# Transformer block on 8 cores: a paced queue of weight loads, and the last group's turned scores moved ahead of the third group's exponential

### What does this kernel compute?

```python
x = x + tanh(g_xattn[0]) * xattn0(layernorm(x), ctx)   # 16 heads of 16, 375 context keys + 112 own keys, softmax
x = x + tanh(g_ffn[0])   * moe(layernorm(x))           # shared SwiGLU (2 x 128) + 16 experts of 128, top 4 by sigmoid gate
x = x + tanh(g_xattn[1]) * depool(layernorm(x), ctx, lens)  # rmsnorm, W_in, scan over patches, gathered by a cumulative count
x = x + tanh(g_ffn[1])   * bitnet(layernorm(x))        # ternary weights W1, W2 (256 x 1024), 8-bit activations, gelu
```

### What does the change do?

The loads of SyncE behind the projection weights are held back by waits on earlier loads, so that about three are in flight. Each pair of experts comes in two loads (up weights, down weights), w1 and w2 in two halves each. The last group's turned scores stand behind the shift of that group, ahead of the third group's exponential; they wait for the second group's sums to leave bank 5, and their fillers write bank 7. The count of patch ends goes to bank 2 between the fillers behind the last scores; ScalarE's Relu of it comes before the third exponential, and the exponential of the distances right behind that one. With `WARM_S = 3` there are four fillers there in place of three.

```diff
@@ -34,7 +34,8 @@
 NE, TOPK, HID = 16, 4, 128
 NB = (NE + 2) // 2
 H4 = 4 * D
-WB = 2 * 2 * 2 * HID + 2 * D
+UPS = 2 * 2 * 2 * HID
+WB = UPS + 2 * D
 LN_EPS = 1e-5
 LOGP = -0.001
 DT = -math.log(-math.expm1(LOGP))
@@ -182,9 +183,10 @@
         hf = sb("hf", [128, H4])
         hqT = sb("hqT", [128, 8 * T], BF16)
 
-        in_x, in_cst, in_cst2, in_wv, in_k, in_v, in_proj, in_win, in_w1, in_w2, in_rows, in_lens, in_pat, in_gate, in_one = (
-            sem("in_" + n) for n in "x cst cst2 wv k v proj win w1 w2 rows lens pat gate one".split())
+        in_x, in_cst, in_cst2, in_wv, in_k, in_v, in_proj, in_win, in_rows, in_lens, in_pat, in_gate, in_one = (
+            sem("in_" + n) for n in "x cst cst2 wv k v proj win rows lens pat gate one".split())
         in_qk = [sem(f"in_qk{i}") for i in range(2)]
+        in_w1, in_w2, in_down = ([sem(f"in_{n}_{i}") for i in range(k)] for n, k in (("w1", 2), ("w2", 2), ("down", NB)))
         in_ffn = [sem(f"in_ffn{i}") for i in range(NB)]
         y_out = sem("y_out")
         names = ("sq_act xc mean_dve root xT_pe xT_out q_pe k_pe v_pe v_own q_dve q_act k_act pads wp_zero v_pad nm_zero pv_act "
@@ -232,15 +234,48 @@
             for j in range(GH):
                 sp.dma_start(wproj[STRIP * j:STRIP * j + DH, :, :], wproj_in[j]).then_inc(in_proj, 16)
             sp.dma_start(wproj[DH:DH + 1, 0, :], bproj_in).then_inc(in_proj, 16)
-            for b in range(NB):
-                sp.dma_start(ffn[:, b, :], ffn_in[b]).then_inc(in_ffn[b], 16)
-                if b == 0:
-                    sp.dma_start(gate[:, :, :], gate_in).then_inc(in_gate, 16)
-                    sp.dma_start(win[:, :], win_in).then_inc(in_win, 16)
-                    sp.dma_start(rows[0:T, :], rows_in.broadcast_to([T, R_N])).then_inc(in_rows, 16)
-                if b == 2:
-                    sp.dma_start(w1[:, :], w1_in).then_inc(in_w1, 16)
-                    sp.dma_start(w2[:, :], w2_in).then_inc(in_w2, 16)
+            def ups(b):
+                sp.dma_start(ffn[:, b, 0:UPS], ffn_in[b, :, 0:UPS]).then_inc(in_ffn[b], 16)
+
+            def downs(b):
+                sp.dma_start(ffn[:, b, UPS:], ffn_in[b, :, UPS:]).then_inc(in_down[b], 16)
+
+            sp.wait_ge(in_v, 16)
+            ups(0)
+            sp.wait_ge(in_cst2, 16)
+            downs(0)
+            sp.wait_ge(in_proj, 80)
+            sp.dma_start(gate[:, :, :], gate_in).then_inc(in_gate, 16)
+            sp.dma_start(win[:, :], win_in).then_inc(in_win, 16)
+            sp.wait_ge(in_ffn[0], 16)
+            sp.dma_start(rows[0:T, :], rows_in.broadcast_to([T, R_N])).then_inc(in_rows, 16)
+            sp.wait_ge(in_down[0], 16)
+            ups(1)
+            sp.wait_ge(in_win, 16)
+            downs(1)
+            sp.wait_ge(in_rows, 16)
+            ups(2)
+            sp.wait_ge(in_ffn[1], 16)
+            downs(2)
+            sp.wait_ge(in_down[1], 16)
+            sp.dma_start(w1[:, 0:H4], w1_in[:, 0:H4]).then_inc(in_w1[0], 16)
+            sp.wait_ge(in_ffn[2], 16)
+            sp.dma_start(w1[:, H4:], w1_in[:, H4:]).then_inc(in_w1[1], 16)
+            sp.wait_ge(in_down[2], 16)
+            sp.dma_start(w2[:, 0:H4], w2_in[:, 0:H4]).then_inc(in_w2[0], 16)
+            sp.wait_ge(in_w1[0], 16)
+            sp.dma_start(w2[:, H4:], w2_in[:, H4:]).then_inc(in_w2[1], 16)
+            sp.wait_ge(in_w1[1], 16)
+            ups(3)
+            downs(3)
+            sp.wait_ge(in_w2[0], 16)
+            ups(4)
+            downs(4)
+            sp.wait_ge(in_w2[1], 16)
+            for b in range(5, NB):
+                sp.wait_ge(in_ffn[b - 2], 16)
+                ups(b)
+                downs(b)
             sp.wait_ge(s["y_dve"], 1)
             sp.dma_start(out, xs[0:T, :]).then_inc(y_out, 16)
             sp.wait_ge(y_out, 16)
@@ -380,17 +415,17 @@
             exp(1)
             act.wait_ge(s["ends_pool"], 1)
             a.activation(ends[0:T, 1, :], ends[0:T, 0, :], ACT.Copy, accum_out=bound[0:T, 0:1]).then_inc(s["ends_act"], 1)
+            act.wait_ge(s["cnt_pe"], 1)
+            a.activation(wdep[0:T, 0, :], bank(2)[0:T, 0:T], ACT.Relu, bias=neg1[0:T, :]).then_inc(s["dist_act"], 1)
             exp(2)
-            act.wait_ge(s["cnt_pe"], 1)
-            a.activation(wdep[0:T, 0, :], bank(3)[0:T, 0:T], ACT.Relu, bias=neg1[0:T, :]).then_inc(s["dist_act"], 1)
+            act.wait_ge(s["dist_pool"], 1)
+            a.activation(wdep[0:T, 3, :], wdep[0:T, 1, :], ACT.Exp, scale=-DT).then_inc(s["e_act"], 1)
             act.wait_ge(s["st_pe"], NG)
             act.wait_ge(s["av_pe"], NG - 2)
             for half in range(2):
                 cols = slice(half * 2 * T, (half + 1) * 2 * T)
                 a.activation(probsT[0:CH, 1, :, cols], PS[0:CH, 4:8, cols], ACT.Exp, scale=DH ** -0.5)\
                     .then_inc(s["exp_act"], 1)
-            act.wait_ge(s["dist_pool"], 1)
-            a.activation(wdep[0:T, 3, :], wdep[0:T, 1, :], ACT.Exp, scale=-DT).then_inc(s["e_act"], 1)
             act.wait_ge(in_win, 16)
             for k in range(2):
                 at = slice(k * D, (k + 1) * D)
@@ -400,7 +435,7 @@
 
             def weights_abs(k, half):
 
-                act.wait_ge((in_w1, in_w2)[k], 16)
+                act.wait_ge((in_w1, in_w2)[k][half], 16)
                 at = slice(half * H4, (half + 1) * H4)
                 a.activation((w1q, w2q)[k][:, at], (w1, w2)[k][:, at], ACT.Abs, accum_out=wabs[:, half, k:k + 1])\
                     .then_inc(s["abs_act"], 1)
@@ -595,24 +630,26 @@
             pe.wait_ge(in_cst2, 16)
             denominators(3, 0, 1)
             scores(3)
-            keep_warm(WARM_S, 2)
+            keep_warm(WARM_S - 1, 2)
+            pe.wait_ge(s["bound_pool"], 1)
+            mm(bank(2)[0:T, 0:T], bound[0:T, 1:2].broadcast_to([T, T]), tri, start=True, stop=True)\
+                .then_inc(s["cnt_pe"], 1)
+            keep_warm(WARM_S - 1, 1)
             pe.wait_ge(s["rec_dve"], 1)
+            pe.wait_ge(s["dist_act"], 1)
             scores_t(2)
             pe.wait_ge(s["max_dve"], 7)
             values(1, 5)
             nm_t(3)
+            keep_warm(WARM_SHIFT3, 7)
+            pe.wait_ge(s["sums_dve"], 2)
+            scores_t(3)
             pe.wait_ge(s["exp_act"], 3)
             denominators(1, 1, 2)
-            pe.wait_ge(s["bound_pool"], 1)
-            mm(bank(3)[0:T, 0:T], bound[0:T, 1:2].broadcast_to([T, T]), tri, start=True, stop=True)\
-                .then_inc(s["cnt_pe"], 1)
-            keep_warm(WARM_SHIFT3, 2)
-            scores_t(3)
             values(2, 0)
             pe.wait_ge(s["exp_act"], 4)
             last_denominators((0, 1))
             denominators(1, 2, 3)
-            pe.wait_ge(s["dist_act"], 1)
             last_values((0, 1))
             pe.wait_ge(s["exp_act"], 5)
             last_denominators((2, 3))
@@ -657,6 +694,7 @@
                 last.then_inc(s["up_pe"], 1)
 
             def down(b):
+                pe.wait_ge(in_down[b], 16)
                 pe.wait_ge(s["h_dve"], b + 1)
                 if b == 1:
                     pe.wait_ge(s["dep_dve"], 1)
```

### What did one profiled run look like?

How to read it: one execution, slowest core, us unless ns; L and a number is a source line. 1 busy time by engine, 2 the same in 40 slices (tenths; PEclk the granted TensorE clock), 3 DMA queues, 4 the chain that set the end, 5 groups by cost and what they waited for, 6 DMA issues and landing times.

```text
span 88.8 us, 1960 instructions; the slowest of 8 cores (84.7 to 88.8 us)
## 1 busy us (share of the span) xinstructions
PE 74.7 (84%) x669; PEld 52.7 (59%) x669; DVE 49.3 (56%) x121; ACT 36.3 (41%) x61; POOL 16.1 (18%) x38
## 2 busy tenths in 40 slices
PE   1979999798965928999499999999999979899450
PEld 0326696246354716967169989999999625243330
DVE  3532193797772501634262777963575577778750
ACT  0530532816307299970002245659446730223020
POOL 6336471048520500000500000000000003400000
PEclk9999999999999995559999999999999999999997
DMA  0999999999999999999950000000000000000001
GB/s 5 200 162 175 310 259 230 341 258 243 381 413 330 333 326 301 311 356 315 368 227 24 0 0 0 0 0 0 7 0 0 4 0 4 0 0 0 0 0 52
DMA packets 3855, 13.18 MB, mean 148 GB/s; under 512 B 645, under 2 KB 1510, under 8 KB 3590
## 3 DMA queue, kind: packets, MB, share of 16 engines
q1 hardware_dynamic: 3558, 12.73, 48.1%
q10 hardware_dynamic: 288, 0.33, 1.3%
HBM read 12.95 MB, written 0.11 MB: 147 GB/s over the span
## 4 chain that ended last, share of the span: by engine, by line
PE 63%; DVE 13%; issue 10%; ACT 4%; DMA 3%; POOL 3%; DVEq 1%; POOLq 0%; ACTq 0%
PE banks L655 18%; PE banks L666 8%; PE banks L551 5%; PE banks L487 5%; PE banks L471 4%; PE banks L503 4%; DMA xs<-x 3%; PE banks L544 3%; PE banks L513 3%; DVE xs L857 2%; ACT probsT L352 2%; PE banks L538 2%; PE banks L528 2%; PE banks L520 2%; DVE nm L758 1%
## 5 line engine op out<-in xcount | busy, mean ns | idle before, releaser
L551 PE MATMUL banks<-onesb 128*128 128x512 bf16 x67 | 18.9, 414 | 2.4 <-POOL keys L267 1.9
L655 PEld LDWEIGHTS banks<-xT,ffn_sb 128*128 128x128 f32 x144 | 17.4, 192 | 1.1 <-issue 0.6
L655 PE MATMUL banks<-xT,ffn_sb 128*128 128x112 f32 x144 | 17.5, 275 | 0.1
L551 PEld LDWEIGHTS banks<-onesb 128*128 128x128 bf16 x67 | 6.7, 104 | 10.6 <-issue 6.2
L758 DVE TENSOR_REDUCE nm<-banks 112x2 f32<-112x974 f32 x8 | 9.0, 1169 | 2.8 <-PE banks L487 2.8
L426 ACT ACTIVATE silu<-banks 128x224 f32<-128x224 f32 x9 | 3.2, 358 | 17.8 <-PE banks L655 17.7
L666 PE MATMUL banks<-ffn_sb,hT 128*112 128x256 f32 x36 | 9.4, 383 | 0.3 <-issue 0.2
L857 DVE SCALAR_TENSOR_TENSOR xs<-banks,gsg,xs 112x256 f32<-112x256 f32 x16 | 7.7, 481 | 0.9
L352 ACT ACTIVATE probsT<-banks 125x1792 f32<-125x1792 f32 x3 | 5.0, 1666 | 7.3 <-PE banks L503 7.3
L836 DVE TENSOR_TENSOR hT<-banks,silu 128x224 f32<-128x224 f32 x9 | 3.5, 390 | 6.9 <-ACT silu L426 6.8
L666 PEld LDWEIGHTS banks<-ffn_sb,hT 128*112 128x112 f32 x36 | 5.7, 177 | 1.6 <-issue 0.9
(11 more groups left out here) (160 smaller groups left out, 102.7 us busy)
## 6 DMA issues: line engine op xcount, KB each, us to landing
ffn_sb<-ffn SPq DMA_DIRECT2D x9, 768.0 KB, 23.9
w_sb<-w SPq DMA_DIRECT2D x2, 1024.0 KB, 18.6
rows_sb<-rows SPq DMA_DIRECT2D x1, 784.0 KB, 11.1
vraw<-vctx SPq DMA_DIRECT2D x1, 384.0 KB, 6.6
keys<-kctx SPq DMA_DIRECT2D x4, 93.8 KB, 5.0
win_sb<-win SPq DMA_DIRECT2D x1, 257.0 KB, 8.7
wqk_sb<-wqk ACTq DMA_DIRECT2D x1, 256.0 KB, 4.3
wqk_sb<-wqk SPq DMA_DIRECT2D x1, 256.0 KB, 5.1
```

The lines of the kernel that those rows point to most:

```text
L551: mm(bank(to), onesb[:, 0:128], onesb[:, :], start=True, stop=True)
L655: last = mm(bank(b % 3)[:, i * T:(i + 1) * T], ffn[:, b, at:at + HID], xT[:, k * T:(k + 1) * T], start=k == 0, stop=k == 1)
```

### How long did it take before?

| | before |
|---|---|
| time, median of 2 runs | 90.43 us (90.2 to 90.66) |
| profiled execution, its own time | 90.39 us |
| its span, slowest core (core 3) | 88.8 us |
| mean granted clock of core 3 | 0.955 |
| core 5: span, mean granted clock | 85.9 us, 0.985 |
| spans of the 8 cores | 84.7 to 88.8 us |
| expert weights: loads issued, median time to land | 10.3 to 19.7 us, 23.9 us |
| expert weights: first read | 45.3 us |
| DMA engines, busy share from 2 to 44 us | over 0.9 |
| TensorE matmul busy | 74.7 us, 84% |
| VectorE, ScalarE, GpSimd busy | 49.3, 36.3, 16.1 us |
| share of the chain that ended last | PE 63%, DVE 13%, issue 10%, ACT 4%, DMA 3%, POOL 3% |

### What did the forecast say?

TensorE was taken to set the end between 24 and 45 us: 85.9 - 1.1 = 84.8, plus 1.6, gives 86.4 us if no core drops its clock, near 89 if one does; weighed to 87.0 us, range 85.0 to 89.8.

### Did it help?

New time over old: 0.974, so faster.

The changed kernel took 89.17 us in the median of 11 runs (87.97 to 91.68), the kernel before 90.84 us in the median of 10 (89.34 to 92.44). The ratio of changed to before is 0.974, with a 95% interval of 0.965 to 0.983: the changed kernel is faster, by about 2.6%, and the interval just leaves open whether it is over 2%. This ratio, like the other one given with an interval, compares only executions that lie within 1.5% of their kernel's fastest and in which neither die lagged behind the other, so it is not the ratio of the two medians (0.982). The profiled execution took 88.27 us.

A forecast was written before the change was run, and what follows sets the result against it.

The forecast's parts named there:

- one core that still drops: Any of the eight cores: a single one whose clock still falls holds the kernel's time near 89 us.
- TensorE at work keeps the clock up: 24 to 45 us: with TensorE busy the clock stays up on most cores, worth 2.9 us.
- Net minus 1.1 us on every core: Last groups' scores: turned scores right behind the shift, minus 1.5 us; count and Relu gating the third group's, plus 0.4.
- the term for the count and its Relu: Third group's turned scores: now gated by the count and its Relu (0.36 us), plus 0.4 us.
- It may shorten the gaps; I count nothing for that: Inside the matmul runs: holding loads back to about three may shorten the gaps; no gain counted.
- If no core drops its clock, 86.4 us: Whole kernel: core 5's span 85.9 us minus 1.1, plus 1.6 between span and time, gives 86.4 us.
- the 2.9 us between cores 3 and 5: Spans before the change, 88.8 and 85.9 us: the difference was taken as what keeping the clock up is worth.
- Holding the loads back should delay nothing: Load queue: DMA engines were full and first expert weights not read before 45.3 us, so no delay.
- way to the other side: Matmul-run gaps lower the clock later, and late w1 and w2 delay ScalarE before the first silu: about 91 us.

The follow-up runs named there:

- a second profile: Profile of the whole change run again, unaltered, on the chip of the order, loads and fillers kernels; median 88.60 us beside 89.79 for the kernel before.
- the first experiments: Order alone, loads alone, fillers alone and the whole change, on one chip: 89.58, 90.10, 88.55 and 88.60 us beside 89.79 for the kernel before.

### Why was the prediction right, and where it missed?

**Main cause.** The kernel got faster because TensorE no longer stands idle in two pieces between 24 and 29 us, and so keeps its full clock on nearly every core. In the kernel before there was a gap of 0.43 to 0.98 us inside the third group's turned scores on every core, and then an idle piece of 0.93 to 0.97 us in which it waited for that group's exponential. The exponential itself takes 1.67 us, but for the first part of it TensorE still had matmuls to do. Its timeline on core 3 of the kernel before, where the number in brackets is the idle time:

```profile
28.63 0.45 PE L520 MATMUL banks<-sums,cst_sb 128*128 128x112 f32 x2 [0.97 <-ACT probsT L352]
```

The granted clock fell to 0.50 (1.2 GHz) on five cores, at 27.7 to 29.0 us: on four in the second piece or just behind it, and on core 0 just ahead of it, 2 us behind a first piece of 0.98 us. On a sixth core it fell at 33.1 us, in a third idle piece of 1.92 us. Four fillers (0.22 us each) put into the wait alone, with nothing moved, gave a median of 88.55 us against 89.79, as low as the whole change on that chip (88.60). There the share of cores with a mean clock below 0.97 fell from 31 of 56 to 4 of 32 with the fillers and to 3 of 32 with the change. On another chip the same fillers, with three loads more, gave 89.09 us against 90.08, and 5 of 32 such cores against 33 of 56.

A second part of the gain does not come from the clock. Cores with a mean clock of 0.99 or more had a mean span of 84.7 us in the kernel before, 84.7 with the fillers alone, 84.8 with the new order alone, 83.5 with the paced loads alone and 83.7 with the whole change. So the paced loads (SyncE's loads held back to about three in flight) take about 1 us off a core that never loses its clock, and the moved work, by itself, takes off nothing there: with the new order of TensorE's and ScalarE's work alone the kernel took 89.58 us. It does help the clock: in its profile no core fell near 29 us, though three of eight fell between 32.4 and 34.7 us.

**Direction and range: right; the size too large.** The forecast was 87.0 us, 3.8% below the 90.43 known then, with 85.0 to 89.8. Measured were 89.17 us and a ratio of 0.974. None of the 11 runs came down to 87.0, the fastest took 87.97, and the median lies where the prediction had put "one core that still drops". On the mechanism, TensorE at work keeps the clock up, it was right: between 24 and 38 us no core of the profiled execution was at 0.50.

**"Net minus 1.1 us on every core" from the order: met on core 5, partly by luck.** On core 5, which kept full clock up to the expert layer in both traces, the projection moved from 35.10 to 33.95 us, minus 1.15. But the term for the count and its Relu, plus 0.4, was 0.9: from the last scores to the third group's turned scores it is 2.66 us, where it was 1.77. And the order alone did not bring the gain: TensorE came sooner to a gap in the middle of the third group's values, which then lasted 1.33 to 2.15 us in place of 0.83 to 1.92, and the cores at full clock were no faster than before.

**"It may shorten the gaps; I count nothing for that": the term that was wrongly put at nothing.** With the new order in both, the gap in the third group's values stood on eight of eight cores without the paced loads, and on three of sixteen with them. With the paced loads alone seven of eight cores had no gap, and six started the projection by 33.6 us at full clock, though the exponential was still waited for. The gap inside the third group's turned scores goes with either of the two.

What the engine waits for in such a gap can be read from the traces: they also hold the packets of a DMA queue marked "instruction", of 16,384 bytes each. Between 23 and 34 us the eight profiled executions have 53 such gaps, of 0.39 to 2.15 us, and every one ends 1.13 to 1.58 us after one of these packets has landed. The packet that goes with the gap in the third group's values landed at 30.5 to 32.2 us in the kernel before and at 30.5 to 32.1 us with the new order alone, so coming there sooner only lengthens the wait; with the paced loads it landed at 26.3 to 30.0 us. So these are waits for the supply of instructions, which the crowded load queue delays; that four fillers move the gap ahead by four matmuls fits. The Trainium skill, "Runtime: NRT & Kernel Launch", section "Instruction fetch mechanics", states that each sequencer fetches its instructions in 16 KiB blocks through a DMA queue of its own, and that crossing a block is mostly hidden. The packets of 16,384 bytes agree with the first; "mostly hidden" does not hold in these traces, where a gap took up to 2.15 us under full DMA engines.

**"If no core drops its clock, 86.4 us": mis-sized.** No core dropped at 29 us, and yet the profiled execution took 88.27, 1.9 us more. The sum was built on core 5 of the kernel before, as a core that "lost next to no clock". That core started its expert layer at 41.56 us and took 26.6 us from its first up matmul to the start of its last down matmul; it stood at 0.81 for 5.1 us in it, where a core at 1.00 took 25.7. Core 0 of the changed kernel, the slowest, needed 27.9 us for the same, from 41.04 to 68.9, with 15 us at 0.81: 1.3 us more. The other 0.6 is that it started at 41.04 and not at 41.56 - 1.1 = 40.5. The mean of an up matmul on core 0 was 289 ns against 275 at 1.00, and of a down matmul 416 against 383. Nor are the 2.9 us between cores 3 and 5 of the kernel before all clock: core 3's gap in the values was 0.8 us longer, 1.92 against 1.10.

The cause of the 0.81 is open. On one chip it stood on the four cores of one die with the paced loads alone and with the whole change, and on no core with the order alone or the fillers alone, so there it goes with the paced loads. In the first profile of the whole change it was on both dies, and in that of the kernel before on two cores of a die. When the last four pairs of experts were not loaded it was on no core, with the same matmuls; when three extra loads ran beside the expert layer of an otherwise unpaced kernel, it did not come. But beside neither of these two was the whole change run on the same chip, so the chip is not excluded as the reason. Nor is it tested whether it counts that the cores come to the expert layer more closely together: 39.7 to 41.0 us with the change, 41.2 to 45.3 before. The Trainium skill, "TensorE: Matmul & The Clock Gate", Part 1, states a peak-current limit that takes a whole die to 13/16 of the full clock, 1.95 GHz, a third state beside 1.2 and 2.4, once a third core of the die runs dense matmuls. 13/16 is 0.8125, and the 0.81 on all four cores of a die agrees; that only cores 4 and 5 of a die showed it in the kernel before does not, nor that with the order alone all eight cores ran the expert layer at 1.00.

**"Holding the loads back should delay nothing": wrong.** In the profile of the changed kernel above, core 7 already waited for the second half of w2 until 41.78 us and took 28.2 us through the expert layer, where the other cores of its die took 26.9 to 27.0. In a second profile ScalarE waited 1.21 and 2.43 us for the halves of w2 on core 2, ahead of the first silu. TensorE was busy 1.05 of 2 us, its clock fell to 0.50 in the expert layer, and that core was the slowest, with 86.2 us where the best had 82.7. The prediction's way to the other side, gaps that pull the clock down a few us later together with late w1 and w2, thus came in two halves: the falls behind the gaps with the new order alone, the late w2 with the paced loads. The late w2 cost time on single cores and did not turn the result.

**What the slowest core makes of it.** The whole change took 1.7 us off the mean core (86.3 to 84.6), but 1.2 us off the median time, which is that of the slowest core: in each of its four executions some core still took 86.2 us or more.

### What carries over to other kernels?

Where the metric is the slowest of several cores, an idle stretch of TensorE costs less by its length than by the clock that it may bring down on one of the cores: look for idle pieces close to each other, and fill the wait before you reorder the work; here four matmuls nobody reads gave, in the median on the same chip, what the whole change gave. A gap "issue" inside a run of equal matmuls that moves with the instruction count, and not with the data, may be a wait for instructions: compare its end with the packets of the "instruction" queue. It is not cured by coming to it sooner, which only lengthened it here; on most cores it went with fewer loads in flight. And a paced queue needs its order checked against every consumer, not the first only: here w2 came late.

### What was not expected of the hardware?

- A gap in a matmul run that no semaphore explains took 0.39 to 2.15 us and ended 1.13 to 1.58 us after a packet of 16,384 bytes of the "instruction" queue had landed, 53 times of 53. With the loads held back, and the order of the kernel before, it vanished on seven of eight cores.
- The falls to 0.50 near 29 us came at two pieces of idle time, none of them over 0.98 us, with 2 us of matmuls in between. The two pieces alone do not decide it: with 0.70 and 0.97 us core 4 fell at 28.7 us, while core 5 kept 1.00 and core 3 kept it to 33.1 us. With the paced loads alone core 2 fell behind one wait for an exponential, while six cores with the same wait kept 1.00.
- A granted clock of 0.81, between the two levels, for up to 15 us at fully busy TensorE: in the first profile on four cores of one die together and for 7 us on the other die, on the chip of the first experiments on one die only and only with the paced loads.
